# A Trainium2 cross-attention and expert feed-forward kernel: the second batch's projection placed ahead of the first mix, a cast and a weight split given to other engines

## The chip, the cores and the metric

The kernel runs on one core of a Trainium2 chip. The metric is the time of one launch in microseconds on the device; of several runs the median is given. The core has a matrix engine (TensorE, PE in the profile), a vector engine (VectorE, DVE), a scalar engine (ScalarE, ACT), GpSimd (POOL) and a queue of transfers (SyncE, SP). They run side by side, each in the order in which its own instructions stand in the program, and wait for each other by semaphores.

## The reference

```python
# x: (4, 512, 512), ctx: (4, 512, 256); layernorm without weights, eps 1e-5
q = ctx @ Wq.T + bq            # (4, 512, 128)
k = ctx @ Wk.T + bk            # (4, 512, 128)
attention = softmax(q @ k.T)   # (4, 512, 512)
x = x + layernorm(x) @ attention
y = layernorm(x)
shared = relu(y @ W_up.T) @ W_down.T
routing, _ = top_k(y @ W_gate.T, 2)                 # of 8 logits
moe = sum(softmax(routing)) * (y @ W_expert)
out = x + shared + moe
```

Four batches of 512 rows are computed, all in float32.

## The kernel before

Each float32 factor is split into two float16 parts, a rounded high part and the remainder as low part, and a product is taken as three float16 products: high x high, low x high, high x low (`product`, lines 273 to 278, so nearly every matmul has line 275, 276 or 277). Usually ScalarE makes the high part (a cast or a multiplication), and VectorE or GpSimd the low part (a subtraction). Weights are first scaled by 16. For the expert weights `wexp`, in tiles k = 0 to 3, GpSimd scales tiles 0 to 2 in place (line 981), ScalarE rounds them (line 632) and GpSimd subtracts (line 986); tile 3 is rounded by ScalarE straight from the unscaled weights (line 628) and its low part is taken by VectorE (line 880).

A batch goes through these stages on TensorE: projections to q and k (batch 1: `project_second_high`, lines 288 to 292, and `project_second_low`, lines 294 to 300), energies (q by k, four tiles of 128 rows), mix (xT by attention, four row tiles), experts and gates, up, down. VectorE takes the row maxima of the energies, ScalarE the exponentials and the row sums. In batch 0 the attention is turned by TensorE transposes (`turn_first`, line 368), ScalarE copies the high part out (`turned_high`, line 571) and VectorE makes the low part (`turned_low`, line 740); in later batches a DMA transpose does the turning. The layer norm ahead of the mix enters as row statistics (`statistics1`, `variance1`) and is applied in `residual` (line 772), which also takes the statistics of the second layer norm. Powers of -1/2 are GpSimd's (`power1`, line 964; `power2`, line 971). In batch 0 the first two tiles of y are turned by TensorE (`turn_y_first`, line 375) and split by `y_turned_high` and `y_turned_low`; the last two are split by `norm` and `y_low` (line 786) and turned by DMA (line 236).

The order of the work is written out by hand at the end of each engine's block (TensorE from line 458, ScalarE from 634, VectorE from 845, GpSimd from 988, SP from 244). No planner moves anything. The change touches batch 0's part of these lists and `xT_high`, `ctx_low`, `xT_low`, `expert`. The loads of weights and of batch 0 are issued at the very start by SP, in the order wqkb, ctx 0, ctx 1, first half of xT, second half of xT, x, wexpg, wup; the next xT load then waits for both low parts of xT (line 221).

In TensorE's list the twelve projection products of batch 1 stand in three places: four behind the energies of batch 0, four behind `turn_first(0)`, and the four low ones behind `turn_first(3)`. ctx of batch 1 is cast by ScalarE (first half) and VectorE (second half); so is xT of batch 0.

Of the kernel before, what the change touches and what calls it, by code (L numbers as in the profile page):

```python
# [11 lines left out]
P = 128  # L12
# [5 lines left out]
def build(nc, x, xT, ctxT, WqkbT, WupT, WdownT, Wexpg, out):  # L18
# [20 lines left out]
    with es:  # L39
# [87 lines left out]

        wexp3_hi_ready, wexp3_split = sem("wexp3_hi_ready"), sem("wexp3_split")
# [5 lines left out]
        xT0_hi_ready = sem("xT0_hi_ready")  # L134
# [137 lines left out]
        def _(pe):  # L272
# [15 lines left out]
            def project_second_high(i):  # L288
                pe.wait_ge(ctx1_hi_ready, 2)
                for c in range(CT):  # L290
                    pe.matmul(proj_bank(1, i)[:], wqk_hi[:, c, i, :], ctx_hi[1][:, c, :], start=(c == 0), stop=False)
                    pe.matmul(proj_bank(1, i)[:], wqk_lo[:, c, i, :], ctx_hi[1][:, c, :], start=False, stop=False)
# [102 lines left out]
            def expert(b, tiles):  # L395
                if b == 0:
                    pe.wait_ge(wexp_split, KT - 1)
                    pe.wait_ge(wexp3_split, 1)
                for t in tiles:
                    if times_sent(b, t):  # L400
                        pe.wait_ge(yT_in[t], times_sent(b, t) * 16)
                    else:
                        pe.wait_ge(y_turned_split, t + 1)
                    pe.wait_ge(x2_ready, b * LT + t + 1)
                    if t == LT - 1:
                        pe.wait_ge(logits_ready, b + 1)
                    rows = slice(t * P, t * P + P)
                    product(low(t)[:], lambda k: yT[:, k, rows], lambda k: yT[:, KT + k, rows],
                            lambda k: wexp_hi[:, k, :], lambda k: wexp_lo[:, k, :], KT).then_inc(expert_ready, 1)
# [50 lines left out]
            project_first()  # L460
            energies_first()
            project_second_high(0)
            pe.wait_ge(constants_ready, 2)
            turn_first(0)
            project_second_high(1)

            pe.wait_ge(xT_hi_ready, 1)
            pe.wait_ge(xT0_hi_ready, 1)
# [16 lines left out]
            for t in range(3):  # L485
                mix_product(t, slice(P, 2 * P))
            turn_first(2)
            turn_first(3)
            project_second_low()
# [36 lines left out]
        def _(act):  # L526
# [9 lines left out]
            def xT_high(b, hs):  # L536
                act.wait_ge(xT_in, b * 16 + 16)
                if b >= 1:
                    act.wait_ge(mix_ready, b * LT)
                for h in hs:  # L540
                    nc.scalar.copy(xT_hi[:, h, :], xT_sb[:, h, :]).then_inc(xT_hi_ready, 1)  # L541
# [99 lines left out]
            act.wait_ge(ctx_in[1], 16)  # L641
            nc.scalar.copy(ctx_hi[1][:, 0, :], ctx_sb[1][:, 0, :]).then_inc(ctx1_hi_ready, 1)
            xT_high(0, halves[:1])
# [12 lines left out]
            weight_high(wexp_in, wexp_hi[:, 3, :], wexp[:, 3, :], wexp3_hi_ready)  # L656
            weight_round(wexp_scaled, 1, wexp_hi[:, 0, :], wexp[:, 0, :], wexp_hi_ready)
            qk_high(1)
            weight_round(wexp_scaled, 2, wexp_hi[:, 1, :], wexp[:, 1, :], wexp_hi_ready)
            weight_round(wexp_scaled, 3, wexp_hi[:, 2, :], wexp[:, 2, :], wexp_hi_ready)  # L660
# [10 lines left out]
            for b in range(B):  # L671
# [25 lines left out]
                if b + 1 < B:  # L697
                    xT_high(b + 1, halves)
# [5 lines left out]
        def _(dve):  # L704
# [133 lines left out]
            def finish(b, t):  # L838
                dve.wait_ge(base_ready, b * LT + t + 1)
                for h, (cols, to) in enumerate(down_parts(b, t)):  # L840
# [13 lines left out]
            nc.vector.tensor_tensor(ctx_lo[0][:, 1, :], ctx_sb[0][:, 1, :], ctx_hi[0][:, 1, :], ALU.subtract).then_inc(ctx_split, 1)  # L854
            dve.wait_ge(bias_ready, 1)
            qk_low_first()
            dve.wait_ge(ctx_in[1], 16)
            nc.vector.tensor_copy(ctx_hi[1][:, 1, :], ctx_sb[1][:, 1, :]).then_inc(ctx1_hi_ready, 1)
# [3 lines left out]
            dve.wait_ge(xT0b_in, 16)  # L862
            nc.vector.tensor_copy(xT_hi[:, halves[1], :], xT_sb[:, halves[1], :]).then_inc(xT0_hi_ready, 1)
            maxima(0, 2)
            inverse_first(1)
            turned_low(0)
            maxima(0, 3)
# [3 lines left out]
            statistics1(0, (0, 1, 2))  # L871
            turned_low(2)
            turned_low(3)
            statistics1(0, (3,))
            variance1(0)
# [3 lines left out]
            dve.wait_ge(wexp3_hi_ready, 1)  # L879
            nc.vector.scalar_tensor_tensor(out=wexp_lo[:, 3, :], in0=wexp[:, 3, :], scalar=W_SCALE, in1=wexp_hi[:, 3, :],  # L880
                                           op0=ALU.mult, op1=ALU.subtract).then_inc(wexp3_split, 1)
# [53 lines left out]
        def _(pool):  # L935
# [7 lines left out]
            def ctx_low(b, tiles):  # L943
                if b == 1:
                    pool.wait_ge(ctx1_hi_ready, 2)
                else:
                    pool.wait_ge(ctx_hi_ready, b - 1)
                for c in tiles:
                    nc.gpsimd.tensor_tensor(ctx_lo[b % 2][:, c, :], ctx_sb[b % 2][:, c, :], ctx_hi[b % 2][:, c, :],
                                            ALU.subtract).then_inc(ctx_split, 1)  # L950

            def xT_low(b):
                for h, half in enumerate(halves):

                    if b == 0:
                        pool.wait_ge((xT_hi_ready, xT0_hi_ready)[h], 1)
                    else:
                        pool.wait_ge(xT_hi_ready, b * 2 + h)
# [28 lines left out]

            xT_low(0)
            ctx_low(1, range(CT))
            weight_scale(wexp_in, wexp, range(KT - 1), wexp_scaled)  # L990
# [4 lines left out]
            power2(0, 1)  # L995
            power2(0, 2)
# [52 lines left out]
```

## Time and profile before

| | |
|---|---|
| time, median of 3 runs | 206.98 us (206.77 to 207.42) |
| the profiled execution | 207.69 us, its span 205.60 us |
| TensorE busy (matmul) | 199.2 us, 97% of the span, 1128 matmuls |
| VectorE busy | 130.8 us, 64% |
| ScalarE busy | 90.5 us, 44% |
| GpSimd busy | 61.1 us, 30% |
| granted TensorE clock | 1.00 in all stretches up to 202.6 us |

The span is the part of an execution that the profile shows; the time holds some 2 us more around it. A busy share says how much an engine does, not whether the kernel waits for it. Matmuls are pipelined: one of 512 columns lasts 0.38 us, but the next starts 0.22 us after it.

### The profile page before, as it was taken

The page shows a single profiled execution, that of the slowest core. Times are in us where ns is not written, and L with a number is a line of the kernel's source. Part 1 is how long each engine was busy: PE and PEld are TensorE (multiplying, and loading weights), DVE is VectorE, ACT ScalarE, POOL GpSimd, SP SyncE. Part 2 cuts the span into 40 slices and gives each one's busy share as a digit, 9 for nine tenths or more (in the row PEclk, how much of TensorE's full clock was granted, in tenths as well). Part 3 has the DMA queues.
Part 4 walks back from the last instruction along what each step waited for, and adds up shares of the span by engine and source line. Part 5 has one row for each costly group of instructions (what it writes and reads, how often), then busy time and mean ns, then how long its engine had stood idle before and what let it go on. Part 6 is the DMA issues. An engine that isn't in the chain of part 4 may idle for free.

```text
span 205.6 us, 3048 instructions
## 1 busy us (share of the span) xinstructions
PE 199.2 (97%) x1128; PEld 98.5 (48%) x1128; DVE 130.8 (64%) x304; ACT 90.5 (44%) x153; POOL 61.1 (30%) x64
## 2 busy tenths in 40 slices
PE   7889999899999999999999999999999999999994
PEld 2349874444444444454444444454444444544443
DVE  1498799989932588677832488776864593036322
ACT  4377857879500255746700163756600541044000
POOL 1059884918860123000770122100450320000000
PEclk9999999999999999999999999999999999999999
DMA  5997500888072122896063122687002059300022
GB/s 217 325 419 285 239 2 3 164 287 165 0 255 102 51 51 54 166 331 118 2 233 124 51 49 56 113 260 140 3 0 102 4 100 108 99 0 0 3 102 102
DMA packets 32367, 25.12 MB, mean 122 GB/s; under 512 B 28000, under 2 KB 28256, under 8 KB 31072
## 3 DMA queue, kind: packets, MB, share of 16 engines
q1 hardware_dynamic: 32352, 24.93, 42.5%
q8 instruction: 9, 0.15, 0.3%
q14 instruction: 6, 0.05, 0.1%
HBM read 13.91 MB, written 4.19 MB: 88 GB/s over the span
## 4 chain that ended last, share of the span: by engine, by line
PE 87%; DVE 8%; DMA 2%; ACT 1%; issue 1%; DVEq 0%
PE big L275 27%; PE big L276 26%; PE big L277 26%; PE big L456 2%; DMA yT<-y_hl 2%; DVE stats L775 1%; DVE x L772 1%; PE big L368 1%; PE big L422 1%; DVE attnT L740 1%; PE big L318 1%; PE big L322 1%; PE big L424 1%; DVE yT L792 1%; DVE qk_lo L715 1%
## 5 line engine op out<-in xcount | busy, mean ns | idle before, releaser
L584 ACT ACTIVATE x<-x,neg_mean 128x512 f32<-128x512 f32 x16 | 11.5, 721 | 57.7 <-DVE neg_mean L781 57.7
L959 POOL TENSOR_TENSOR xT_lo<-xT_sb,xT_hi 128x1024 f16<-128x1024 f32 x8 | 16.9, 2131 | 46.2 <-ACT xT_hi L541 45.6
L971 POOL TENSOR_TENSOR rstd<-var,minus_half 128x1 f32<-128x1 f32 x16 | 12.1, 758 | 55.2 <-DVE neg_mean L781 55.2
L842 DVE SCALAR_TENSOR_TENSOR base<-big,base 128x512 f32<-128x512 f32 (+1 forms) x17 | 11.2, 660 | 24.1 <-PE big L277 24.1
L275 PE MATMUL big<-attnT,xT_hi 128*128 128x512 f16 (+2 forms) x84 | 26.4, 323 | 0.0
L276 PE MATMUL big<-attnT,xT_hi 128*128 128x512 f16 (+2 forms) x84 | 26.4, 323 | 0.0
L277 PE MATMUL big<-attnT,xT_lo 128*128 128x512 f16 (+2 forms) x84 | 26.4, 323 | 0.0
L276 PE MATMUL big<-wdown_lo,hT_hi 128*128 128x512 f16 (+1 forms) x68 | 24.9, 366 | 0.0
L277 PE MATMUL big<-wdown_hi,hT_lo 128*128 128x512 f16 (+1 forms) x68 | 24.9, 366 | 0.0
L275 PE MATMUL big<-wdown_hi,hT_hi 128*128 128x512 f16 (+1 forms) x68 | 24.9, 366 | 0.0
L275 PE MATMUL big<-wexp_hi,yT 128*128 128x512 f16 x64 | 24.2, 379 | 0.6 <-DMA yT<-y_hl 0.6
L275 PE MATMUL big<-yT,wup_hi 128*128 128x512 f16 x64 | 24.3, 379 | 0.0
L277 PE MATMUL big<-wexp_hi,yT 128*128 128x512 f16 x64 | 24.3, 379 | 0.0
L276 PE MATMUL big<-wexp_lo,yT 128*128 128x512 f16 x64 | 24.3, 379 | 0.0
L277 PE MATMUL big<-yT,wup_lo 128*128 128x512 f16 x64 | 24.3, 379 | 0.0
L276 PE MATMUL big<-yT,wup_hi 128*128 128x512 f16 x64 | 24.2, 379 | 0.0
L772 DVE SCALAR_TENSOR_TENSOR x<-big,rstd,x_sb 128x512 f32<-128x512 f32 x16 | 12.0, 748 | 8.4 <-PE big L277 8.4
L835 DVE SCALAR_TENSOR_TENSOR hT_lo<-big,hT_hi 128x512 f16<-128x512 f32 x16 | 11.0, 688 | 9.5 <-ACT hT_hi L620 9.4
L620 ACT ACTIVATE hT_hi<-big 128x512 f16<-128x512 f32 x16 | 9.5, 594 | 10.5 <-PE big L277 10.2
L786 DVE SCALAR_TENSOR_TENSOR y_hl<-x,rstd,y_hl 128x512 f16<-128x512 f32 x14 | 10.5, 747 | 4.0 <-ACT y_hl L596 4.0
L830 DVE SCALAR_TENSOR_TENSOR base<-big,route,x 128x512 f32<-128x512 f32 x16 | 11.5, 740 | 1.3 <-PE big L277 1.3
L562 ACT ACTIVATE ex<-big,neg_max 128x512 f32<-128x512 f32 x16 | 10.9, 682 | 3.1 <-DVE neg_max L723 3.1
(134 smaller groups left out, 338.1 us busy)
## 6 DMA issues: line engine op xcount, KB each, us to landing
x_sb<-in_x SPq DMA_DIRECT2D x4, 1024.0 KB, 5.6
out<-base SPq DMA_DIRECT2D x15, 256.0 KB, 2.4
xT_sb<-in_xT SPq DMA_DIRECT2D x3, 1024.0 KB, 4.9
ctx_sb<-in_ctxT SPq DMA_DIRECT2D x4, 512.0 KB, 6.3
wexpg<-in_Wexpg SPq DMA_DIRECT2D x1, 1040.0 KB, 12.9
xT_sb<-in_xT SPq DMA_DIRECT2D x2, 512.0 KB, 8.5
wup<-in_WupT SPq DMA_DIRECT2D x1, 1024.0 KB, 14.3
wdown<-in_WdownT SPq DMA_DIRECT2D x1, 1024.0 KB, 8.2
```

The costliest lines, as they stand in the source:

```text
L275: pe.matmul(bank_out, lhs_hi(k), rhs_hi(k), start=(k == 0), stop=False)
L276: pe.matmul(bank_out, lhs_hi(k), rhs_lo(k), start=False, stop=False)
L277: mm = pe.matmul(bank_out, lhs_lo(k), rhs_hi(k), start=False, stop=(k == n - 1))
L562: nc.scalar.activation(ex[:, m, :], energy_bank(b, m)[:], ACT.Exp, bias=neg_max[:, b, m:m + 1], scale=1 / W_SCALE**2, accum_out=row_sum[:, ...
L584: nc.scalar.activation(x2[:, t, :], x2[:, t, :], ACT.Identity, bias=neg_mean2[:, b, t:t + 1]).then_inc(x2_centred, 1)
L772: nc.vector.scalar_tensor_tensor(out=x2[:, t, :], in0=low(t)[:], scalar=rstd1[:, b, t:t + 1], in1=x_sb[:, t, :], op0=ALU.mult, op1=ALU.add ...
L786: nc.vector.scalar_tensor_tensor(out=y_hl[:, t, D:2 * D], in0=x2[:, t, :], scalar=rstd2[:, b, t:t + 1], in1=y_hl[:, t, 0:D], op0=ALU.mult, ...
L830: nc.vector.scalar_tensor_tensor(out=base[:, t, :], in0=low(t)[:], scalar=route[:, b, t:t + 1], in1=x2[:, t, :], op0=ALU.mult, op1=ALU.add ...
L835: nc.vector.scalar_tensor_tensor(out=hT_lo[:, f, :], in0=high(f)[:], scalar=0.0, in1=hT_hi[:, f, :], op0=ALU.max, op1=ALU.subtract).then_i ...
L842: nc.vector.scalar_tensor_tensor(out=base[:, t, cols], in0=to[:, cols], scalar=1 / W_SCALE**2, in1=base[:, t, cols], op0=ALU.mult, op1=ALU ...
L959: nc.gpsimd.tensor_tensor(xT_lo[:, half, :], xT_sb[:, half, :], xT_hi[:, half, :], ALU.subtract).then_inc(xT_split, 1)
L971: nc.gpsimd.tensor_tensor(rstd2[:, b, t:t + 1], var2[:, b, t:t + 1], minus_half[:, 0:1], ALU.pow).then_inc(rstd2_ready, 1)
```

## The change

- ctx of batch 1 is cast by VectorE alone, in one instruction, ahead of `qk_low_first`. ScalarE's half is gone.
- The high projection products of batch 1 stand ahead of the energies of batch 0 (q) and behind them (k), the low ones behind `turn_first(0)`. GpSimd makes ctx's low part before that of xT.
- xT of batch 0 is cast by ScalarE alone, in two instructions, and TensorE waits for both.
- The mix product of tile 2, columns 128 to 255, stands behind `turn_first(2)` and `turn_first(3)`.
- Expert tile 3 goes the way of the others: GpSimd scales and subtracts, and ScalarE rounds tiles 2 and 3 in one instruction. VectorE's part is gone. ScalarE's `qk_high(1)` stands ahead of the expert weights.
- VectorE takes `maxima(0, 3)` earlier, the first layer norm's statistics of tile 0 ahead of `inverse_first(2)`, and those of tiles 1 to 3 with `variance1(0)` ahead of `turned_low(2)`.

The semaphores that go with this are left out of the diff, and so are lines around the edits.

```diff
--- before.py
+++ after.py
@@ -286,7 +283,7 @@
             def project_second_high(i):
-                pe.wait_ge(ctx1_hi_ready, 2)
+                pe.wait_ge(ctx1_hi_ready, 1)
                 for c in range(CT):
@@ -394,8 +391,7 @@
                 if b == 0:
-                    pe.wait_ge(wexp_split, KT - 1)
-                    pe.wait_ge(wexp3_split, 1)
+                    pe.wait_ge(wexp_split, KT)
                 for t in tiles:
@@ -458,14 +454,14 @@
             project_first()
+            project_second_high(0)
             energies_first()
-            project_second_high(0)
+            project_second_high(1)
             pe.wait_ge(constants_ready, 2)
             turn_first(0)
-            project_second_high(1)
...
-            pe.wait_ge(xT_hi_ready, 1)
-            pe.wait_ge(xT0_hi_ready, 1)
+            project_second_low()
...
+            pe.wait_ge(xT_hi_ready, 2)
             pe.wait_ge(turned_hi_ready, 1)
@@ -482,11 +478,11 @@
             pe.wait_ge(turned_split, 2)
-            for t in range(3):
-                mix_product(t, slice(P, 2 * P))
+            mix_product(0, slice(P, 2 * P))
+            mix_product(1, slice(P, 2 * P))
             turn_first(2)
             turn_first(3)
-            project_second_low()
+            mix_product(2, slice(P, 2 * P))
             pe.wait_ge(exp_ready, 4)
@@ -533,11 +529,13 @@
-            def xT_high(b, hs):
+            def xT_high(b):
                 act.wait_ge(xT_in, b * 16 + 16)
...
                     act.wait_ge(mix_ready, b * LT)
-                for h in hs:
+                for n, h in enumerate(halves):
+                    if b == 0 and n == 1:
+                        act.wait_ge(xT0b_in, 16)
                     nc.scalar.copy(xT_hi[:, h, :], xT_sb[:, h, :]).then_inc(xT_hi_ready, 1)
@@ -638,9 +636,7 @@
             qk_high_first()
-            act.wait_ge(ctx_in[1], 16)
-            nc.scalar.copy(ctx_hi[1][:, 0, :], ctx_sb[1][:, 0, :]).then_inc(ctx1_hi_ready, 1)
-            xT_high(0, halves[:1])
+            xT_high(0)
             exps(0, 0)
@@ -653,11 +649,10 @@
             turned_high(3)
-            weight_high(wexp_in, wexp_hi[:, 3, :], wexp[:, 3, :], wexp3_hi_ready)
+            qk_high(1)
             weight_round(wexp_scaled, 1, wexp_hi[:, 0, :], wexp[:, 0, :], wexp_hi_ready)
-            qk_high(1)
             weight_round(wexp_scaled, 2, wexp_hi[:, 1, :], wexp[:, 1, :], wexp_hi_ready)
-            weight_round(wexp_scaled, 3, wexp_hi[:, 2, :], wexp[:, 2, :], wexp_hi_ready)
+            weight_round(wexp_scaled, KT, wexp_hi[:, halves[1], :], wexp[:, halves[1], :], wexp_hi_ready)
             weight_scale(wexp_in, wgate, wgate_scaled)
@@ -695,7 +690,7 @@
                 if b + 1 < B:
-                    xT_high(b + 1, halves)
+                    xT_high(b + 1)
                 relu_high(b, 3)
@@ -852,33 +847,28 @@
             nc.vector.tensor_tensor(ctx_lo[0][:, 1, :], ctx_sb[0][:, 1, :], ctx_hi[0][:, 1, :], ALU.subtract).then_inc(ctx_split, 1)
+            dve.wait_ge(ctx_in[1], 16)
+            nc.vector.tensor_copy(ctx_hi[1][:], ctx_sb[1][:]).then_inc(ctx1_hi_ready, 1)
             dve.wait_ge(bias_ready, 1)
             qk_low_first()
-            dve.wait_ge(ctx_in[1], 16)
-            nc.vector.tensor_copy(ctx_hi[1][:, 1, :], ctx_sb[1][:, 1, :]).then_inc(ctx1_hi_ready, 1)
             maxima(0, 0)
...
             inverse_first(0)
-            dve.wait_ge(xT0b_in, 16)
-            nc.vector.tensor_copy(xT_hi[:, halves[1], :], xT_sb[:, halves[1], :]).then_inc(xT0_hi_ready, 1)
             maxima(0, 2)
+            maxima(0, 3)
             inverse_first(1)
             turned_low(0)
-            maxima(0, 3)
+            statistics1(0, (0,))
             inverse_first(2)
...
             inverse_first(3)
-            statistics1(0, (0, 1, 2))
+            statistics1(0, (1, 2, 3))
+            variance1(0)
             turned_low(2)
             turned_low(3)
-            statistics1(0, (3,))
-            variance1(0)
             qk_low(1)
...
             residual(0, 1)
-            dve.wait_ge(wexp3_hi_ready, 1)
-            nc.vector.scalar_tensor_tensor(out=wexp_lo[:, 3, :], in0=wexp[:, 3, :], scalar=W_SCALE, in1=wexp_hi[:, 3, :],
-                                           op0=ALU.mult, op1=ALU.subtract).then_inc(wexp3_split, 1)
             residual(0, 2)
@@ -942,7 +932,7 @@
                 if b == 1:
-                    pool.wait_ge(ctx1_hi_ready, 2)
+                    pool.wait_ge(ctx1_hi_ready, 1)
                 else:
@@ -951,11 +941,7 @@
                 for h, half in enumerate(halves):
...
-                    if b == 0:
-                        pool.wait_ge((xT_hi_ready, xT0_hi_ready)[h], 1)
-                    else:
-                        pool.wait_ge(xT_hi_ready, b * 2 + h)
+                    pool.wait_ge(xT_hi_ready, b * 2 + h + 1)
                     nc.gpsimd.tensor_tensor(xT_lo[:, half, :], xT_sb[:, half, :], xT_hi[:, half, :],
@@ -985,14 +971,15 @@
+            ctx_low(1, range(CT))
             xT_low(0)
-            ctx_low(1, range(CT))
-            weight_scale(wexp_in, wexp, range(KT - 1), wexp_scaled)
+            weight_scale(wexp_in, wexp, range(KT), wexp_scaled)
             power1(0)
...
             power2(0, 1)
+            weight_low(wexp_hi_ready, 3, wexp_lo, wexp, wexp_hi, (3,), wexp_split)
             power2(0, 2)
...
             nc.gpsimd.tensor_tensor(wgate_hl[:, :, 1, :], wgate, wgate_hl[:, :, 0, :], ALU.subtract).then_inc(wgate_split, 1)
```

## Rows read from the trace of the kernel before

**Rows 1.** Busy time by stretch: the stretch, its length, each engine's busy time, PE's clock

```profile
39.05:202.60 163.55, 163.55 (x868) 76.60 (x868) 101.38 (x234) 64.44 (x107) 38.00 (x37) 1.00 0.40 102
```

**Rows 2.** Timeline of TensorE: start, duration, instruction, idle before and its releaser

```profile
9.91 0.39 PE L342 MATMUL big<-qk_hi 128*128 128x512 f16 x1 [0.89 <-ACT qk_hi L546]
10.79 0.39 PE L346 MATMUL big<-qk_lo,qk_hi 128*128 128x512 f16 x1 [0.49 <-DVE qk_lo L708]
...
21.26 1.03 PE L298 MATMUL big<-ctx_lo,wqk_hi 128*128 128x512 f16 x4
...
29.10 0.66 PE L375 MATMUL big<-identity,y 128*128 128x128 f32 x4 [0.27 <-ACT y L590]
...
39.05 0.38 PE L275 MATMUL big<-wexp_hi,yT 128*128 128x512 f16 x1 [0.56 <-DMA yT<-y_hl]
```

**Rows 3.** Timeline of SP, the issues of loads

```profile
1.18 0.89 SPq L213 DMA_DIRECT2D ctx_sb<-in_ctxT  x2
...
3.53 0.96 SPq L251 DMA_DIRECT2D wexpg<-in_Wexpg  x1
```

**Rows 4.** DMA issues by load: KB each, us from issue to landing

```profile
ctx_sb<-in_ctxT SPq DMA_DIRECT2D x1, 512.0 KB, 6.5
...
xT_sb<-in_xT SPq DMA_DIRECT2D x1, 512.0 KB, 8.8
...
wexpg<-in_Wexpg SPq DMA_DIRECT2D x1, 1040.0 KB, 12.9
```

**Rows 5.** Timeline of VectorE

```profile
9.72 1.54 DVE L708 SCALAR_TENSOR_TENSOR qk_lo<-big,bias_scaled,qk_hi 128x512 f16<-128x512 f32 x3 [2.75 <-ACT qk_hi L546]
11.17 0.42 DVE L858 CAST ctx_hi<-ctx_sb 128x512 f16<-128x512 f32 x1
...
13.38 1.23 DVE L863 CAST xT_hi<-xT_sb 128x1024 f16<-128x1024 f32 x1
...
18.36 1.86 DVE L753 BATCH_NORM_STATS2 stats<-x_sb 128x6 f32<-128x512 f32 x3
21.65 1.29 DVE L740 SCALAR_TENSOR_TENSOR attnT<-big,attnT 128x512 f16<-128x512 f32 x2 [1.43 <-ACT attnT L571]
...
23.85 0.17 DVE L760 TENSOR_SCALAR var<-mean_var 128x4 f32<-128x4 f32 x1
...
25.33 0.75 DVE L772 SCALAR_TENSOR_TENSOR x<-big,rstd,x_sb 128x512 f32<-128x512 f32 x1
...
29.04 0.86 DVE L880 SCALAR_TENSOR_TENSOR wexp_lo<-wexpg,wexp_hi 128x512 f16<-128x512 f32 x1
...
34.72 0.76 DVE L786 SCALAR_TENSOR_TENSOR y_hl<-x,rstd,y_hl 128x512 f16<-128x512 f32 x1
...
39.21 2.90 DVE L798 SCALAR_TENSOR_TENSOR wup_lo<-wup,wup_hi 128x512 f16<-128x512 f32 x4
```

**Rows 6.** Timeline of ScalarE

```profile
10.71 1.06 ACT L541 CAST xT_hi<-xT_sb 128x1024 f16<-128x1024 f32 x1
12.41 0.69 ACT L562 ACTIVATE ex<-big,neg_max 128x512 f32<-128x512 f32 x1 [0.63 <-DVE neg_max L723]
...
30.40 0.72 ACT L590 ACTIVATE y<-x,rstd 128x512 f32<-128x512 f32 x1 [0.51 <-POOL rstd L971]
31.02 0.56 ACT L600 CAST yT<-big 128x512 f16<-128x512 f32 x1
```

**Rows 7.** Timeline of GpSimd

```profile
19.14 4.64 POOL L981 TENSOR_SCALAR wexpg<-wexpg 128x512 f32<-128x512 f32 x3
24.18 1.04 POOL L964 TENSOR_TENSOR rstd<-var,minus_half 128x4 f32<-128x4 f32 x1 [0.40 <-DVE neg_mean L762]
...
25.45 2.27 POOL L986 TENSOR_TENSOR wexp_lo<-wexpg,wexp_hi 128x512 f16<-128x512 f32 x2
```

**Rows 8.** Timeline about 100 us, VectorE's and GpSimd's

```profile
101.80 1.62 DVE L760 TENSOR_SCALAR var<-mean_var 128x4 f32<-128x4 f32 x1
...
99.17 4.22 POOL L959 TENSOR_TENSOR xT_lo<-xT_sb,xT_hi 128x1024 f16<-128x1024 f32 x2 [17.36 <-ACT xT_hi L541]
```

More of the change, by code:

```diff
@@ L126, in build @@
         wexp_scaled, wexp_hi_ready, wexp_split = sem("wexp_scaled"), sem("wexp_hi_ready"), sem("wexp_split")
-        wexp3_hi_ready, wexp3_split = sem("wexp3_hi_ready"), sem("wexp3_split")
         wup_hi_ready, wup_split = sem("wup_hi_ready"), sem("wup_split")
@@ L133, in build @@
         ctx_hi_ready, ctx_split = sem("ctx_hi_ready"), sem("ctx_split")
-        xT0_hi_ready = sem("xT0_hi_ready")
         xT_hi_ready, xT_split = sem("xT_hi_ready"), sem("xT_split")
```

## The prediction

> **What bounds the kernel now.** I read first the table of busy time by stretch [rows 1]: from 39.05 us to its last matmul TensorE is busy for 163.55 of 163.55 us, at full granted clock. Nothing behind 39.05 us waits on anything, so the kernel is as long as the time at which TensorE reaches the third expert tile of batch 0, plus a fixed remainder. All that the change touches lies before that point. The timeline of TensorE up to there [rows 2] shows its gaps: 0.89 us before the first energy product (ScalarE's first cast of q and k), 0.49 us (VectorE's low part), 0.27 us ahead of the first turn of y (it waits for ScalarE's y) and 0.56 us at 39.05, where it waits for the DMA transpose of the third y tile. Matmul starts lie 0.217 us apart for 512 columns (four in 1.03 us less the 0.38 us that one lasts alone, over three). Last the timelines of VectorE, ScalarE and GpSimd [rows 5 to 7] say what each gap hangs on. The transpose hangs on VectorE's low part of y at 34.72 [rows 5], and that on a VectorE that is never idle from 21.65 on. So there are two limits side by side: TensorE's work ahead of the third expert tile, and VectorE's queue between the first residual (25.33) and 34.72. A gain must come off both.
>
> **TensorE's side.** The same 12 projection matmuls of batch 1 are issued, at other places. Four (high parts of q) move ahead of the energies. TensorE is free there from 9.02 (9.91 less 0.89), and up to 10.79 it needs only 0.22 us for one energy product [rows 2]. The four take 4 x 0.217 = 0.87 us, so they fit if ctx_hi of batch 1 is ready by 10.79 - 0.22 - 0.87 = 9.70 us. The transfer: the second ctx load is issued at 1.18 + 0.47 = 1.65 (five issues in the 2.35 us between the two rows of [rows 3]) and lands 6.5 us later [rows 4], at 8.15. VectorE then casts all of it alone. A cast of 512 columns takes 0.42 us, one of 1024 took 1.23 us [rows 5]; ready between 8.9 and 9.4. Both ends are in time, and both end before VectorE's first qk_lo at 9.72, so the cast lies wholly in a wait. The second four take the slot of the first (from 10.79 eleven energy products of 0.217 us end at 13.18, before and after), the low-part four take the slot of the second, since ctx_lo is now first in GpSimd's queue: from about 9.2, two of 2.27 us together for the like form [rows 7], done by 11.6, wanted at 14.8. So the four at 21.26 [rows 2] vanish from there: -0.87 us. The mix product of the third tile (12 of 128 columns, 12 x 0.217/4 = 0.65 us) moves behind the last two transposes; that costs TensorE nothing and brings the transposes, and ScalarE's and VectorE's copies behind them, 0.65 us forward. TensorE begins the last quarter of the mix (mix_first) 0.87 us earlier, at 22.57 instead of 23.43, and is through 48 x 0.109 us later, at 27.8 (before 28.67). The wait of 0.27 us before the turn of y goes too if y is there by 27.8 (below). With the DMA wait of 0.56 us TensorE alone would allow 0.87 + 0.43 + 0.70 = 2.0 us; 0.43 is 29.10 - 28.67, the 0.27 us of idle with the 0.16 us by which a last matmul outlasts its slot, and 0.70 is the 0.56 likewise.
>
> **ScalarE's cast of xT.** It casts both halves now, 1.06 us each [rows 6], the first from 10.2 (VectorE takes over the ctx cast that stood ahead of it). The second half is issued at 1.18 + 3 x 0.47 = 2.6 and lands at 2.6 + 8.8 = 11.4 [rows 3, 4], so the cast ends at 12.4. The first exponential started at 12.41 [rows 6], waiting for VectorE. Cost: nothing, by a hair; VectorE's 0.42 us cast at 11.17 goes and makes the maximum 0.1 us earlier. One tenth late would be covered, since VectorE takes the first inverse only behind the second maximum, just ahead of its cast at 13.38. VectorE loses the 1.23 us at 13.38, which lay on no path to TensorE.
>
> **VectorE's side.** Statistics of tile 0 go behind turned_low(0), those of 1 to 3 stay at 18.36 (pitch 0.59) and end at 20.14; the four aggregations take 0.39 (23.85 less 23.46, where the last statistic's slot behind the low parts of 21.65 ends), so the scale of the variance (line 760) comes at 20.53, in the wait before turned_low(2), which the transposes now release at 21.65 - 0.65 = 21.0. Here I expect a collision. Line 760 took 0.17 us at 23.85 with GpSimd idle [rows 5], but 1.62 us at 101.80, and it ended at 103.42, when GpSimd's pair of xT_lo, begun at 99.17, ended at 103.39 [rows 8]: this 128x4 operation stands until GpSimd's running instruction is done. In the new order GpSimd is then scaling the expert weights. These land at 3.53 + 12.9 = 16.43 [rows 3, 4]; GpSimd is free before (ctx_lo to 11.6, xT_lo's two of 2.1 us to 15.7), so its four scalings, 4.64 us for three with a pitch of 1.57 [rows 7], run at 16.5, 18.1, 19.6 and 21.2, to 22.7. Line 760 stands from 20.53 to 21.11, then runs in the gap between two scalings, and line 762 right behind it. turned_low(2) starts at 21.2 and (3) at 21.8 (pitch 0.60 [rows 5]), done at 22.5, just within TensorE's 22.57. So this costs nothing, with 0.1 us to spare.
>
> The Trainium skill (SBUF — State Buffer, Who interferes with whom) has it that VectorE in a two-port mode and GpSimd exclude each other for a whole instruction and that whoever issues first gets the pair. By that rule line 762 too is a candidate to be shut out, by the fourth scaling; what this would do is the first rival below.
>
> qk_low(1) follows (its ScalarE part comes right behind turned_high(3) now) and ends at 23.8. The first residual needs the mix of tile 0, 22.57 + 11 x 0.108 + 0.27 = 24.04, and rstd1: GpSimd 22.7 + 1.04 = 23.75 [rows 7]. So it starts at 24.06 instead of 25.33: -1.27 us. From there to the y low part VectorE took 34.72 - 25.33 = 9.39 us without a break: four residual groups, two turned lows of 0.60 and the expert low part (29.04, 0.86 with 0.08 overlap) [rows 5]. That last one goes to GpSimd: -0.78 us, and a residual group is (9.39 - 0.78 - 1.20)/4 = 1.85 us. One bubble comes: y_turned_low(0) would start at 24.06 + 3 x 1.85 = 29.6, but waits for ScalarE, whose copy before ended at 31.58, 2.46 us after tile 1's mean (29.12, the overlap of 0.08 behind the start of 29.04), 0.51 of it waiting for GpSimd's rstd, which VectorE's expert low part was holding up [rows 5, 6]. Without that, 2.0 us after 27.86: a bubble of 0.25 us. Sum: 1.27 + 0.78 - 0.25 = 1.80 us.
>
> GpSimd's added work: a fourth scaling (1.57) and low part (1.14) in place of VectorE's. rstd2 of tile 0 follows power1 (22.7), shift and two low parts: before 24.18 to 27.72 [rows 7], so 22.7 to 26.2, with rstd done at 26.8, y at 27.5, in time for TensorE's 27.8. The last expert low part ends at 29.5, wanted at 31.4. SP issues the next xT and wdown loads as soon as xT_lo is done, so at about 15.7, behind all loads in flight; they are wanted only behind the expert products.
>
> **Sum.** VectorE's side gives 1.80, TensorE's 2.0; the smaller holds, less a few hundredths for handing over: 1.7 us. The wup low parts (39.21, 2.90 us [rows 5]), which TensorE's up product wants right after that expert tile, hang on the same VectorE queue and come forward equally. Behind 39.05 all is a shift. The profiled execution took 207.69 us (span 205.60); it would become 206.0. The median of the runs shown is 206.98, 0.34% lower; I subtract from it: 206.98 - 1.65 = **205.3 us**, rounding down for small losses.
>
> **Rivals.** A, the lock bites twice: the fourth scaling gets in ahead of line 762, which stands to 22.7. turned_low(3) is done at 24.0, mix_first starts 24.05 (later than before), the first residual 25.5. With 0.78 us saved in the queue and no expert low part, the y low part comes at 34.4: gain 0.3 us, 206.7. For it: at 101.80 line 760 was shut out, and no GpSimd instruction stood ready behind, so who wins a gap is not shown; against: line 762 is issued 0.1 us behind 760, and the gap between scalings is 0.07 us. Chance 0.17.
> B, slower: the same, and the expert weights land later than 16.43, because the xT and wdown loads are now issued at 15.7, while they are under way. Each 0.1 us of it moves the end of the fourth scaling, rstd1, and with them turned_low and the residuals. From 0.35 us on the kernel is slower than before; the 1 MB loads move at about 1 MB in 2.5 us, so a shared finish costs up to 0.8 us: 207.4. Against: the landings of [rows 4] are in order of issue, as in a queue. Chance 0.06.
> C, ctx of batch 1 or the second half of xT lands late (a cast after 9.70 or 12.5 delays the whole softmax one for one; both landings come from one execution): 0.5 us of the gain lost, 205.8. Chance 0.17.
> D, no bubble and TensorE's limit reached: 2.0 to 2.1 us, 204.9. Chance 0.15. The forecast itself has 0.45.
>
> **Numbers.** What a measurement here can tell from no change is 0.3%, 0.62 us. Forecast, C and D are beyond it (0.77), A within, B slower; with something kept for gains of about 0.5 us: faster 0.76, same 0.18, slower 0.06. Range 204.8 (D and a little) to 206.7 (A).
>
> **What the profile would show.** Right: projection matmuls of batch 1 from about 9 us without moving the 10.79 one; no idle before the turn of y; first residual at 24.1; y low part at 32.9; third expert tile at 37.3. Line 760 near 20.5 lasting 0.6 us instead of 0.17, line 762 0.16. Wrong: line 762 above 1 us and mix_first near 24 (A); the scalings starting after 16.8 (B); the first exponential after 12.5 or qk_lo after 9.8 (C); or an idle TensorE anywhere behind 37.3, which would mean that something there did not shift.

## The result and the profile after

The changed kernel takes 205.21 us in the median of six runs (205.04 to 205.61), the kernel before 206.99 us in six (206.77 to 207.42). The ratio is 0.9909, with a 95% interval of 0.9895 to 0.9923: 1.8 us less, where 1.65 were forecast (205.3 us, range 204.8 to 206.7).

The two profiled executions stand further apart than that: span 203.0 us against 205.6. Of these 2.6 us, 0.87 lie at the start, and I do not count them to the change. The first rows are TensorE's start in the profile of the kernel before, the second the same in the profile after (start, duration, instruction, idle before):

```profile
1.17 4.45 PE L456 MATMUL big<-zeros 128*128 128x512 f16 x10 [1.17 <-DVE zeros L845]
5.41 1.06 PE L318 MATMUL big<-ctx_hi,wqk_hi 128*128 128x512 f16 x3
6.26 1.02 PE L322 MATMUL big<-ctx_hi,wqk_lo 128*128 128x512 f16 x3
7.12 0.60 PE L318 MATMUL big<-ctx_hi,wqk_hi 128*128 128x512 f16 x3
```

```profile
1.17 3.64 PE L452 MATMUL big<-zeros 128*128 128x512 f16 x10 [1.17 <-DVE zeros L840]
5.22 0.61 PE L315 MATMUL big<-ctx_hi,wqk_hi 128*128 128x512 f16 x3 [0.41 <-DVE ctx_hi L842]
5.82 0.61 PE L319 MATMUL big<-ctx_hi,wqk_lo 128*128 128x512 f16 x3
```

The instructions up to there are the same. In the one execution three products take 1.06 and 1.02 us up to 7 us, in the other 0.61 from the start, and the ten warming products 4.45 against 3.64. Until then the starts lie 0.43 us apart (ten in 4.45 us less the last one's length), twice the 0.217 us of later ones. The column of the granted clock reads 1.00 for both kernels there, so whether it is the clock stays open. Between executions of one kernel this moment moves too: in three profiles of the changed kernel the first low energy product starts at 9.92, 10.20 and 10.49 us. I count from that product: 10.79 us before, 9.92 after.

TensorE after [rows 2 answers to it]:

```profile
9.07 0.38 PE L339 MATMUL big<-qk_hi 128*128 128x512 f16 x1
9.92 0.39 PE L343 MATMUL big<-qk_lo,qk_hi 128*128 128x512 f16 x1 [0.47 <-DVE qk_lo L703]
...
13.96 1.03 PE L295 MATMUL big<-ctx_lo,wqk_hi 128*128 128x512 f16 x4
...
26.94 0.60 PE L372 MATMUL big<-identity,y 128*128 128x128 f32 x4
...
36.34 0.38 PE L272 MATMUL big<-wexp_hi,yT 128*128 128x512 f16 x1 [0.21 <-issue]
```

VectorE, GpSimd and ScalarE after [rows 5 to 7 answer to them]:

```profile
7.45 0.69 DVE L851 CAST ctx_hi<-ctx_sb 128x1024 f16<-128x1024 f32 x1 [0.48 <-DMA ctx_sb<-in_ctxT]
8.86 1.53 DVE L703 SCALAR_TENSOR_TENSOR qk_lo<-big,bias_scaled,qk_hi 128x512 f16<-128x512 f32 x3 [0.72 <-ACT qk_hi L544]
...
19.66 0.17 DVE L755 TENSOR_SCALAR var<-mean_var 128x4 f32<-128x4 f32 x1
19.74 0.60 DVE L757 TENSOR_SCALAR neg_mean<-mean_var 128x4 f32<-128x4 f32 x1
20.11 1.29 DVE L735 SCALAR_TENSOR_TENSOR attnT<-big,attnT 128x512 f16<-128x512 f32 x2
...
23.21 0.75 DVE L767 SCALAR_TENSOR_TENSOR x<-big,rstd,x_sb 128x512 f32<-128x512 f32 x1 [0.49 <-PE big L274]
...
29.02 0.69 DVE L787 TENSOR_TENSOR yT<-big,yT 128x512 f16<-128x512 f32 x1 [0.16 <-ACT yT L598]
...
32.08 0.75 DVE L781 SCALAR_TENSOR_TENSOR y_hl<-x,rstd,y_hl 128x512 f16<-128x512 f32 x1
...
15.69 6.20 POOL L967 TENSOR_SCALAR wexpg<-wexpg 128x512 f32<-128x512 f32 x4 [0.94 <-DMA wexpg<-in_Wexpg]
21.96 1.04 POOL L950 TENSOR_TENSOR rstd<-var,minus_half 128x4 f32<-128x4 f32 x1
...
10.66 1.05 ACT L539 CAST xT_hi<-xT_sb 128x1024 f16<-128x1024 f32 x1 [0.23 <-DMA xT_sb<-in_xT]
11.61 0.68 ACT L560 ACTIVATE ex<-big,neg_max 128x512 f32<-128x512 f32 x1
```

Counted from the first low energy product:

| | before | after | gain | forecast |
|---|---|---|---|---|
| first residual | 14.54 | 13.29 | 1.25 | 1.27 |
| low part of the third y tile | 23.93 | 22.16 | 1.77 | 1.80 |
| third expert tile | 28.26 | 26.42 | 1.84 | 1.7 |
| from there to the end of the span | 166.55 | 166.66 | -0.11 | 0 |

TensorE's wait of 0.27 us ahead of the turn of y is gone. Of the 0.56 us ahead of the third expert tile 0.21 is left; the row puts it down to "issue", but it goes when the DMA transpose starts earlier (e6, below). VectorE's expert low part is out of its queue.

### The profile page after: what moved, and what is told of

Read it like the earlier page. It is cut to its first block, busy times and chain, and to the rows that moved or that the text cites. A ratio compares the mean times of both kernels' runs of the same rounds, so it can differ in the third digit from the quotient of the medians.

```text
span 203.0 us, 3045 instructions
## 1 busy us (share of the span) xinstructions
PE 197.6 (97%) x1128; PEld 98.0 (48%) x1128; DVE 129.8 (64%) x302; ACT 90.7 (45%) x152; POOL 63.2 (31%) x66
## 4 chain that ended last, share of the span: by engine, by line
PE 86%; DVE 8%; DMA 2%; ACT 2%; issue 1%; SPq 0%; DVEq 0%
PE big L272 27%; PE big L273 27%; PE big L274 27%; DMA ctx_sb<-in_ctxT 2%; DVE row_max L716 2%; DVE wup_lo L793 1%; DVE stats L770 1%; DVE x L767 1%; PE big L365 1%; DVE y_hl L781 1%; PE big L418 1%; DVE yT L787 1%; PE big L420 1%; PE big L315 1%; PE big L319 1%
```

## The experiments

Every run was timed beside the kernel before on its chip. "Distance" is the time from the first low energy product to the third expert tile; it leaves the start out, but comes from one profile of each run. The semaphores that go with an edit are left out of the cuts.

| run | median us | kernel before beside it | distance us |
|---|---|---|---|
| changed kernel | 205.21 | 206.99 | 26.42 |
| a2, changed again | 205.47 | 206.99 | 27.01 |
| a3, changed a third time | 205.38 | 207.29 | 26.36 |
| e1, expert tile back on VectorE | 205.49 | 206.93 | 26.85 |
| e2, expert edit alone on the kernel before | 207.90 | 206.93 | 28.91 |
| e3, one scaling instruction | 205.37 | 206.93 | 26.44 |
| e4, old projection order | 206.31 | 206.93 | 27.88 |
| e6, finer waits | 205.09 | 206.99 | 26.07 |
| e9, scaling with two inputs | 205.72 | 206.99 | 26.76 |
| e10, xT cast back on VectorE | 205.80 | 206.99 | 26.59 |
| e11, late xT | 207.27 | 207.29 | 32.06, part of it at half clock |
| e12, late xT, cast by VectorE | 206.34 | 207.29 | 27.58 |
| e13, e6 and a relu low part earlier | 205.16 | 207.29 | 26.07 |

**Which part carries it: e1, e2, e4.**

```diff
# e1, on the changed kernel (VectorE, ScalarE, GpSimd)
             residual(0, 1)
+            dve.wait_ge(wexp3_hi_ready, 1)
+            nc.vector.scalar_tensor_tensor(out=wexp_lo[:, 3, :], in0=wexp[:, 3, :], scalar=W_SCALE, ...)
...
-            weight_round(wexp_scaled, KT, wexp_hi[:, halves[1], :], wexp[:, halves[1], :], wexp_hi_ready)
+            weight_round(wexp_scaled, 3, wexp_hi[:, 2, :], wexp[:, 2, :], wexp_hi_ready)
+            weight_high(wexp_in, wexp_hi[:, 3, :], wexp[:, 3, :], wexp3_hi_ready)
...
-            weight_scale(wexp_in, wexp, range(KT), wexp_scaled)
+            weight_scale(wexp_in, wexp, range(KT - 1), wexp_scaled)
...
-            weight_low(wexp_hi_ready, 3, wexp_lo, wexp, wexp_hi, (3,), wexp_split)
```

> The changed kernel with expert tile 3 back on its old way (ScalarE rounds it from the unscaled weights, VectorE takes its low part between the residuals of tiles 1 and 2, GpSimd scales three tiles). Theory (VectorE's queue from the first residual to the y low part sets the third expert tile): 0.78 us come back into that queue, 0.23 us of them in the bubble that it has now before y_turned_low(0), so the y low part starts 0.55 us later behind the first low energy product, TensorE's third expert tile likewise, and the time is 205.21 + 0.55 = 205.8 us. Rival (the gain was TensorE's 0.87 us and its removed waits alone; the expert move was free either way): 205.2 us.

Measured: 205.49 us, 1.44 below the kernel before beside it where the change brought 1.78; the distance grows by 0.43, where 0.55 was expected. The intervals of the two ratios overlap a little (0.9914 to 0.9954 here). VectorE's and TensorE's rows of e1:

```profile
27.08 0.68 DVE L876 SCALAR_TENSOR_TENSOR wexp_lo<-wexpg,wexp_hi 128x512 f16<-128x512 f32 x1
...
36.93 0.38 PE L273 MATMUL big<-wexp_hi,yT 128*128 128x512 f16 x1 [0.64 <-DMA yT<-y_hl]
```

The low part takes 0.60 of the queue (its row less the 0.08 of overlap), not 0.78 as in [rows 5]; the bubble that it fills takes 0.23 back. The wait for the DMA transpose is there again. So the expert edit is worth some 0.3 to 0.4 us, in the new order.

```diff
# e2, on the kernel before: the expert edit alone (VectorE's low part goes too, not shown)
-            weight_scale(wexp_in, wexp, range(KT - 1), wexp_scaled)
+            weight_scale(wexp_in, wexp, range(KT), wexp_scaled)
...
             power2(0, 1)
+            weight_low(wexp_hi_ready, 3, wexp_lo, wexp, wexp_hi, (3,), wexp_split)
```

> The kernel before with only the expert edit: GpSimd scales four tiles and takes all low parts, VectorE's part is gone. Theory (the parts need each other, since GpSimd's queue is late in the old order): the fourth scaling pushes power1 from 24.18 to about 25.4, rstd1 to 26.4, the first residual from 25.33 to 26.5; less 0.78 us in VectorE's queue, plus a bubble of 0.2: the y low part 0.6 us later than before, 207.6 us. Rival (an instruction less in VectorE's queue is a gain wherever the queue is the bound): 0.78 us less, 206.2 us.

Measured: 207.90 us, ratio 1.0047 (1.0031 to 1.0063): the same edit makes the kernel before slower. VectorE's first residual and TensorE's turn of y in e2:

```profile
25.89 0.75 DVE L769 SCALAR_TENSOR_TENSOR x<-big,rstd,x_sb 128x512 f32<-128x512 f32 x1 [0.77 <-POOL rstd L958]
...
29.66 0.66 PE L374 MATMUL big<-identity,y 128*128 128x128 f32 x4 [1.53 <-ACT y L588]
```

The residual waits for GpSimd's power, 15.81 us behind the first low energy product where it was 14.54, 1.27 us later where 1.2 were expected. GpSimd's scalings stand 8.35 us behind the first low energy product there (18.43 us) and 5.77 in the changed kernel (15.69), so a fourth one holds the power up in the old order alone. I had not foreseen the 1.53 us at the turn of y, where TensorE waits for ScalarE's y. The loss in time is 0.97 us, not 0.6, though the distance grows by only 0.65; the rest is not explained.

```diff
# e4, on the changed kernel
-            project_second_high(0)
             energies_first()
-            project_second_high(1)
+            project_second_high(0)
             turn_first(0)
-            project_second_low()
+            project_second_high(1)
...
             mix_product(2, slice(P, 2 * P))
+            project_second_low()
```

> The changed kernel with the twelve projection products of batch 1 in the old places on TensorE (high parts of q behind the energies, of k behind turn_first(0), low parts behind the transposes and the moved mix product). Theory: the 0.87 us that were hidden in the wait for the first q and k stand again ahead of the mix, mix_first and the first residual come 0.87 us later, VectorE's queue as well (a bubble of it may take 0.1), 206.0 us. Rival (VectorE's queue alone carries the gain and TensorE's order is off the path): 205.2 us.

Measured: 206.31 us, only 0.62 below the kernel before. Its distance is 1.46 us above the changed kernel's, but in e4's profile the second half of xT lands late, as in a2's (next experiments). Against a2 it is 27.88 - 27.01 = 0.87 us, the time of four products, and the first exponential is equally late in both (2.35 and 2.33 us). The rest is the landing. So of 1.8 us about 0.9 come from the projection order and 0.4 from the expert edit. Where the other 0.5 comes from no run shows.

**The lock: e3 and e9.** In e3 ScalarE's roundings wait for the one instruction.

```diff
# e3, on the changed kernel
-            weight_scale(wexp_in, wexp, range(KT), wexp_scaled)
+            pool.wait_ge(wexp_in, 16)
+            nc.gpsimd.tensor_scalar(wexp, wexp, W_SCALE, None, ALU.mult).then_inc(wexp_scaled, 1)
```

> The changed kernel with the four scalings of the expert weights written as one GpSimd instruction of 128x2048. Theory (a small VectorE operation on two SBUF tensors stands until GpSimd's running instruction is done): the scaling runs about 6.0 us without a gap, to 21.7 us on the changed kernel's clock; one of the two variance operations, 0.6 us long now, stands until then, some 1.9 us; turned_low(2) starts at 21.6 instead of 20.1, mix_first waits until 22.95 instead of 21.70, and the time is 205.2 + 1.2 = 206.4 us. Rival (GpSimd lets VectorE in between pieces of an instruction, as the first variance operation, 0.17 us long in the middle of a scaling, suggests): no more than 0.6 us of standing, 205.2 us.

Measured: 205.37 us. The theory fails. GpSimd and VectorE in e3:

```profile
16.16 5.37 POOL L977 TENSOR_SCALAR wexpg<-wexpg 128x2048 f32<-128x2048 f32 x1 [0.94 <-DMA wexpg<-in_Wexpg]
...
20.11 1.45 DVE L755 TENSOR_SCALAR var<-mean_var 128x4 f32<-128x4 f32 x1
20.18 1.38 DVE L757 TENSOR_SCALAR neg_mean<-mean_var 128x4 f32<-128x4 f32 x1
20.56 1.29 DVE L735 SCALAR_TENSOR_TENSOR attnT<-big,attnT 128x512 f16<-128x512 f32 x2
```

Both variance operations stand until 21.56, just behind GpSimd's end at 21.53. But the two turned low parts start at 20.56, a few hundredths behind ScalarE's copy, and take their usual 1.29 us while both still stand. A long record of a small operation need not be an engine held up: the next instruction has to be read with it. The rival too is only half right, since no piece of the long instruction let them through.

In the kernel before, at 101.80, the queue did stand: the second operation came at 103.33, with GpSimd's end (103.39). There GpSimd read two tensors. In batches 1 to 3 all fourteen profiles show the same. e9 puts that into the new order (`sixteens` is a tensor that GpSimd fills at the start):

```diff
# e9, on the changed kernel (GpSimd)
-            weight_scale(wexp_in, wexp, range(KT), wexp_scaled)
+            weight_scale(wexp_in, wexp, range(2), wexp_scaled)
+            nc.gpsimd.tensor_tensor(wexp[:, halves[1], :], wexp[:, halves[1], :], sixteens[:], ALU.mult).then_inc(wexp_scaled, 2)
```

> The changed kernel with GpSimd's scalings of expert tiles 2 and 3 written as one product of two tensors (wexp times a tensor of sixteens, 128x1024) instead of a tensor and a constant. It runs about 2.1 us, over the 19.7 us at which the variance operations come. Theory (GpSimd with two inputs in SBUF shuts VectorE's small operation out wholly and with it VectorE's queue, as at 101.80 us of the kernel before; with one input only the record is long and the queue goes on, as the run with one long scaling showed, where turned_low(2) started at 20.56 while both variance operations stood until 21.56): the first variance operation stands to about 21.0, turned_low(2) starts then, 0.9 us late, mix_first 0.5 us late, 205.7 us. Rival (VectorE's queue goes on in either case): 205.2 us.

GpSimd and VectorE in e9:

```profile
18.61 2.37 POOL L979 TENSOR_TENSOR wexpg<-wexpg,sixteens 128x1024 f32<-128x1024 f32 x1
...
19.97 1.04 DVE L756 TENSOR_SCALAR var<-mean_var 128x4 f32<-128x4 f32 x1
20.92 0.16 DVE L758 TENSOR_SCALAR neg_mean<-mean_var 128x4 f32<-128x4 f32 x1
20.99 1.27 DVE L736 SCALAR_TENSOR_TENSOR attnT<-big,attnT 128x512 f16<-128x512 f32 x2
```

Now the second operation and the turned low part come only at 20.92 and 20.99, when GpSimd is done (20.98), though ScalarE's copy was there at 20.39. The distance is 0.34 us longer than the changed kernel's, where 0.5 was expected. The time is 205.72 us beside 205.47 for the changed kernel (a2), with intervals that overlap.

It isn't a clean rule of one input against two. In a3, the changed kernel once more, VectorE's queue was held for a while beside a scaling with one input:

```profile
20.23 0.45 DVE L755 TENSOR_SCALAR var<-mean_var 128x4 f32<-128x4 f32 x1
20.59 0.16 DVE L757 TENSOR_SCALAR neg_mean<-mean_var 128x4 f32<-128x4 f32 x1
20.68 1.29 DVE L735 SCALAR_TENSOR_TENSOR attnT<-big,attnT 128x512 f16<-128x512 f32 x2
```

GpSimd's fourth scaling runs from 20.05 to 21.54. The second operation starts 0.36 us behind the first where 0.08 is usual, but long before that scaling's end. It cost nothing, since the turned low part could not start before ScalarE's copy. In e2 the instruction behind the pair starts 0.49 us behind the second operation (23.23 to 23.72) where 0.07 is usual, beside a one-input scaling too, though ScalarE's part for it was there by 23.07. So beside a two-input instruction the queue stood until its end in every case on record; beside a one-input scaling it was held for 0.3 to 0.4 us at most, and mostly not at all. In no profile did it stand until the scaling's end, which the rival that I priced (the lock bites twice) needs. The Trainium skill (SBUF — State Buffer, Who interferes with whom) has GpSimd and a two-port VectorE operation exclude each other for the whole instruction. The records of 1.45 and 1.04 us agree with that; those of a2 and e4, where both variance operations took 0.16 to 0.17 us in the middle of a scaling, do not, and the measurements decide. Why it differs from one execution to the next stays open.

**The landing of xT: a2, e10, e11, e12.** The expectation of a2, a repetition:

> The changed kernel itself, beside the others of this call: 205.2 us, gain 1.7 to 1.8 us over the kernel before.

Its profiled execution took 205.97 us, its runs 205.10 to 205.97. ScalarE in it, and TensorE's first transposes:

```profile
11.58 1.04 ACT L539 CAST xT_hi<-xT_sb 128x1024 f16<-128x1024 f32 x1 [0.20 <-DMA xT_sb<-in_xT]
12.53 0.68 ACT L560 ACTIVATE ex<-big,neg_max 128x512 f32<-128x512 f32 x1
...
14.39 0.63 PE L365 MATMUL big<-identity,ex 128*128 128x128 f32 x4 [0.79 <-ACT ex L565]
```

The cast waits for its load, and the first exponential starts 0.95 us behind the cast's start: 2.33 us behind the first low energy product (12.53 - 10.20), 1.69 in the profile after and 1.62 in the kernel before. TensorE waits 0.79 us instead of 0.16, and the distance is 0.59 longer. This is the second half of the forecast's case C, in one of three profiles of this kernel.

```diff
# e10, on the changed kernel (ScalarE, VectorE)
-            xT_high(0)
+            xT_high(0, halves[:1])
...
             inverse_first(0)
+            dve.wait_ge(xT0b_in, 16)
+            nc.vector.tensor_copy(xT_hi[:, halves[1], :], xT_sb[:, halves[1], :]).then_inc(xT0_hi_ready, 1)
```

> The changed kernel with the second half of xT of batch 0 cast by VectorE again, behind inverse_first(0). Theory (the first exponential now hangs on the landing of that half: it starts 0.95 us after the cast, in every profile so far of the new order, at 11.61, 12.07 and 12.46): the first exponential starts when its maximum is ready, 1.6 us after the first qk_lo product's start, whatever the load does; 0.1 us or less gained where the load is early, up to 0.6 where it is late; median 205.0 us, and a smaller spread. Rival (VectorE's queue pays for the cast with a later turned_low(0)): 205.4 us.

Measured: 205.80 us (205.32 to 206.06) beside 205.47 for the changed kernel, no gain. The first exponential does start 1.56 us behind the first low energy product, but VectorE's queue pays: its first residual comes at 13.51 us instead of 13.29. My 205.0 was wrong; the rival's way is the one seen, though its 205.4 was too little.

```diff
# e11, on the changed kernel; e12 has it on e10
-            sp.dma_start(xT_sb[:, halves[1], :], xT[0][:, halves[1], :]).then_inc(xT0b_in, 16)
             load_x(0)
+            sp.dma_start(xT_sb[:, halves[1], :], xT[0][:, halves[1], :]).then_inc(xT0b_in, 16)
```

> The changed kernel with two loads in the other order: x of batch 0 ahead of the second half of xT. That half then lands when x did, about 2.5 us later, near 13.2. Theory (the first exponential stands behind ScalarE's cast of that half): it starts about 0.95 us behind the landing, 2.5 us later than in the changed kernel, and the whole softmax chain with it: 205.3 + 2.4 = 207.7 us, slower than the kernel before. Rival (the cast has slack, the late profiles were late for another reason): under 206 us.

> The same load order in the kernel with that half cast by VectorE behind inverse_first(0). Theory (there the cast stands behind the first exponential's maximum, so a late landing costs only what VectorE has queued behind): the first exponential stays 1.6 us behind the first low energy product, VectorE's third maximum comes 0.4 us later, 206.1 us, some 1.6 us below the run before this one. Rival (a late half costs the same wherever it is cast, since TensorE's first mix product waits for it): 207.7 us too.

Measured: e11 207.27 us (ten runs from 206.75 to 210.75; ratio of all but the longest to the kernel before 1.0011, 0.9984 to 1.0038), e12 206.34. The half lands at 13.9 us, 2.3 to 3.3 us later than in the profiles of the changed kernel that show a wait for it. That eats the whole gain with the cast on ScalarE, and half of it with the cast on VectorE. TensorE in e11's profiled execution, the longest of the ten:

```profile
16.74 1.08 PE L365 MATMUL big<-identity,ex 128*128 128x128 f32 x4 [3.45 <-ACT ex L565]
```

And its busy time by stretch (the last three figures are the granted clock, DMA share and GB/s):

```profile
16.70:18.00 1.30, 1.26 (x5) 0.99 (x6) 0.74 (x3) 0.70 (x3) 1.22 (x2) 0.50 0.45 189
18.00:20.00 2.00, 2.00 (x11) 1.11 (x10) 1.44 (x3) 1.74 (x4) 1.92 (x2) 0.50 0.82 262
...
24.00:28.00 4.00, 4.00 (x50) 3.79 (x48) 3.27 (x11) 2.86 (x6) 1.24 (x2) 1.00 0.04 16
```

After 3.45 us without work TensorE is granted 0.50, 1.2 GHz, and four transposes take 1.08 us instead of 0.63; from 24 us it has 1.00 again. Over the whole execution that makes a mean clock of 0.984. Of the other nine runs one is lowered too, to 0.992 (209.48 us); eight have 0.999 or 1.0, so the loss in the median is not the clock's.

VectorE and ScalarE in e12:

```profile
13.95 0.69 DVE L858 CAST xT_hi<-xT_sb 128x1024 f16<-128x1024 f32 x1 [0.89 <-DMA xT_sb<-in_xT]
...
11.95 0.69 ACT L560 ACTIVATE ex<-big,neg_max 128x512 f32<-128x512 f32 x1 [0.66 <-DVE neg_max L718]
```

The same landing, 13.9 us; here the exponential starts two microseconds ahead of the cast, in e11 (14.87) behind it.

**Toward a faster version: e6 and e13.**

```diff
# e6, on the changed kernel (VectorE; TensorE's up)
             residual(0, 3)
+            y_low(0, 2)
             y_turned_low(1)
...
-                if b == 0:
-                    pe.wait_ge(wup_split, KT)
...
+                    for k in range(KT):
+                        if b == 0 and f == 0:
+                            pe.wait_ge(wup_split, k + 1)
```

> The changed kernel with two edits on what ends last now: VectorE takes the low part of the third y tile ahead of y_turned_low(1), so its DMA transpose starts 0.6 us earlier, and TensorE's first up product waits for each of the four wup low parts by itself instead of for all four. Theory (TensorE stands 0.36 us start to start ahead of the third expert tile and 0.15 to 0.2 us ahead of the up product): both go, 0.5 us less, 204.7 us. Rival (y_turned_low(1) is then late for the second expert tile, wanted at 33.0 and ready at 32.8, or something behind is waited for next): 205.2 us.

Measured: 205.09 us beside 205.47 for the changed kernel, with intervals (0.9893 to 0.9927 and 0.9904 to 0.9940) that overlap. The third expert tile comes 0.35 us earlier (26.07), the first up product 0.54 (29.06 against 29.60). Then a wait that the changed kernel hasn't, from TensorE's table of waits in e6 (us, times, longest):

```profile
PE big L272 <- DVE hT_lo L833: 0.4, 1, 0.4
```

The first down product starts 42.55 us behind the first low energy product, 42.56 in the changed kernel. VectorE's queue between y and the relu low parts has not moved, so all was given back there. e13 takes one low part forward:

```diff
# e13, on e6 (VectorE)
                 relu_low(b, 2)
+                if b == 0:
+                    relu_low(b, 3)
                 add_expert(b, 1)
                 add_expert(b, 2)
-                relu_low(b, 3)
+                if b >= 1:
+                    relu_low(b, 3)
```

> The run with finer waits, and in batch 0 VectorE takes the fourth relu low part ahead of two of the expert additions. Theory (the finer waits let TensorE reach the up products 0.54 us earlier, and 0.38 us of it were given back at the first down product, which waited for that low part in a VectorE queue that had not moved): the wait is gone, the down product starts 0.5 us earlier than in the changed kernel behind the first low energy product, 0.5 us less than the changed kernel of this call, 204.7 us. Rival (the next wait is a few tenths behind, or the additions are late for the mix of batch 1): no less than the run with finer waits, 205.1 us.

> The changed kernel beside the others of this call: 205.3 us.

Measured: e13 205.16 us (204.54 to 205.27), a3 205.38 (205.13 to 205.86). The down product starts at 42.01 instead of 42.56 in a3, 0.55 us where 0.5 was expected, and the wait is gone. In time it is 0.2 us in the medians (ratio to the kernel before 0.9889, 0.9872 to 0.9905, against 0.9909, 0.9892 to 0.9925), which the intervals do not tell from nothing; 204.7 was expected. e13's profiled execution starts late, its first low energy product at 10.67 us against 10.49 in a3's; its two best runs, 204.54 and 204.59, are below the best of the changed kernel (205.04). That e13 is faster than the changed kernel is not shown.

## Why the prediction was right, and where not

- **The bound.** That nothing behind the third expert tile waits held: 166.66 us against 166.55 from there to the end, the gain is handed on whole. e6 shows how little was left behind it: 0.5 us more would not have passed the down product.
- **TensorE's side.** The four products fit into the wait; e4 against a2 prices them at 0.87 us, as forecast. The cast of ctx took 0.69 us, the lower end: at 13.38 of the kernel before it had taken 1.23, with GpSimd busy beside it.
- **VectorE's side.** First residual -1.25 (forecast 1.27), y low part -1.77 (1.80), the bubble 0.23 us (0.25, start to start). The 0.78 us for the expert low part was its cost beside a running low part of GpSimd (28.20 to 29.36 us in the kernel before); in the new order it is 0.60 (e1). The sum is untouched, since what left the old queue was the old cost.
- **The wrong step: the collision.** I let turned_low(2) wait for the variance operations until the running scaling ends, 0.2 us late, with 0.1 us to spare for TensorE. It starts at 20.11 while line 757 stands until 20.34, right behind ScalarE's copy. I had carried [rows 8], where GpSimd reads two tensors, over to an instruction that reads one. Rival A with its chance of 0.17 was built on the same step. With one scaling of 5.37 us, a harder case, it did not come (e3), and the holds seen in a3 and e2 are too short for it. That the wrong step did not move the forecast is luck: I had priced it at nothing because 0.1 us was to spare.
- **ScalarE's cast of xT "at nothing, by a hair".** True for the profile after (0.07 us) and not for a2 and e4, 0.6 us each: the late half of case C, given 0.17, came in one of three profiles of this kernel.
- **The sum.** 1.84 us at the third expert tile instead of 1.7: nothing was lost in handing over, from the y low part to the tile it took 4.26 us instead of 4.33. The limit of TensorE, put at 2.0 us, was too low as well: e6 has no wait left ahead of that tile and reaches it 28.26 - 26.07 = 2.19 us earlier than the kernel before. The sum had left out that before the first expert tile a product started 0.36 us behind the last one (32.40 to 32.76) instead of 0.22, and a slower turn of y (0.49 us for four transposes, now 0.44).

## What to carry to other kernels

Work taken off a bounding engine has to be looked at where it lands: the expert edit alone costs 0.5%, since GpSimd's power then comes 1.3 us late, and in the new order, with GpSimd's scalings 2.6 us earlier, the same edit brings 0.3 to 0.4 us. Look at what a cast that waits for a load holds up. With the late landing the cast ahead of the first exponential left nothing of the gain (e11) and the cast behind it half (e12), and one profile with an early landing hides that. Compare profiles from an event behind the start, and follow a gain to the next wait on the queue that did not move.

## What the runs showed of the hardware

- The pace of TensorE's first products changes at a moment that moves from execution to execution: three projection products took 1.06 us in one and 0.61 in another, and the first low energy product came between 9.88 and 10.79 us in fourteen profiles.
- After 3.45 us of waiting TensorE was granted 0.50 in the stretches from 16.7 to 22 us (e11).
- A VectorE operation of 128x4 between SBUF tensors can stand until GpSimd's instruction is done (1.45 us in e3, 1.04 in e9). Where GpSimd read two tensors, VectorE's queue stood with it to the end. Where GpSimd read one, the next instructions ran past (e3), or came 0.28 us late (a3), or nothing stood at all (a2).
- GpSimd scaled 128x2048 in 5.37 us as one instruction, and in 6.20 as four.
